# Destination-to-source messages scattered to their sorted place, loaded in order, and worked on three batches at a time

## The diff under test

`s2d_sort_pass` appends the source as a 65th column to each message and scatters the message itself, instead of the integer row, to the rank of its edge; its plain store of the messages falls away, and the buffer `back` has six turns. `sorted_order` takes the place of the second `prepare_order`: it loads the sorted messages with their keys in four pieces and reads the keys from them. `d2s_pass` takes the place of `pna_pass`: it loads the messages in order by plain DMA, so that GpSimd only scatters; buffers have two to four turns; TensorE runs two batches ahead, ScalarE scales the matmul results (eight instructions a batch), VectorE adds them over the whole batch (three instructions of 128x256), and in one turn the engines work on different batches.

```diff
--- before.py
+++ after.py
...
+def sorted_order(nc, S, K, name, rows, index, flags, counts):
...
+        by_batch = rows.rearrange("(b s) f -> b s f", s=BS)
+            @block.sync
+            def _(sp):
+                for k in range(TB):
+                    if k >= 2:
+                        sp.wait_ge(keys_taken, k - 1)
+                    sp.dma_start(piece[k % 2][:, :, :], by_batch[:, k * P:(k + 1) * P, :]).then_inc(loaded[k % 2], 16)
+                sp.wait_ge(cnt_made, 1)
+                for j, tile in enumerate((same, rcnt)):
+                    sp.dma_start(flags[j, :].rearrange("(b s) -> b s", s=BS), tile[:, :]).then_inc(stored, 16)
+                sp.wait_ge(stored, 32)
+                for k in range(TB):
+                    dve.wait_ge(loaded[k % 2], 16 * (k // 2 + 1))
+                    dve.tensor_copy(key[:, k * P:(k + 1) * P], piece[k % 2][:, :, D]).then_inc(keys_taken, 1)
+                dve.wait_ge(keys_taken, TB)
+                dve.wait_ge(sides_in, 32)
+                dve.tensor_tensor(same[:, 1:BS], key[:, 1:BS], key[:, 0:BS - 1], ALU.is_equal)
+                link(dve.tensor_tensor(same[:, 0:1], key[:, 0:1], left[:, :], ALU.is_equal))
+                dve.tensor_copy(inner[:, 0:BS - 1], same[:, 1:BS])
+                link(dve.tensor_tensor(inner[:, BS - 1:BS], key[:, BS - 1:BS], right[:, :], ALU.is_equal))
+                dve.scalar_tensor_tensor(end[:, :], inner[:, :], SKIP, key[:, :], ALU.mult, ALU.add).then_inc(end_made, 1)
+                link(dve.tensor_tensor_scan(local[:, :], same[:, :], K.ones[0:B, 0:BS], 0.0, ALU.mult, ALU.add))
+                dve.tensor_tensor_scan(unbroken[:, :], same[:, :], K.ones[0:B, 0:BS], 1.0, ALU.mult, ALU.mult
+                                       ).then_inc(ends_made, 1)
+                dve.wait_ge(ends_turned, 1)
...
-def pna_pass(nc, S, K, side, table, index, gather_fields, end_field, flags, counts, aggregates, other=None):
+def d2s_pass(nc, S, K, side, table, index, flags, counts, aggregates):
+    B, NG, NM, NR = S.B, 4, 3, 4
...
+        got = [sb(f"got{r}", [P, TB, DK]) for r in range(NG)]
+        fl, pen = many("fl", [P, 2, BS], NM), many("pen", [P, BS], NM)
+        msg, pair = many("msg", [P, BS], NM), many("pair", [P, BS], NM)
+        sums, tops, agg = sb("sums", [P, BS]), two("tops", [P, BS]), two("agg", [P, BS])
+        last_sum, last_top = sb("last_sum", [P, 1]), sb("last_top", [P, 1])
+        part = two("part", [P, 2, TB, D])
+        rows = [sb(f"rows{r}", [P, TB, DAW]) for r in range(NR)]
+        p_m = [ps(f"p_m{u}", [P, BS]) for u in range(2)]
+        p_o = [ps(f"p_o{u}", [P, 2, 2, 256]) for u in range(2)]
...
+                for h in range(B):
+                    pool.wait_ge(rows_made, h + 1)
+                    pool.nop(nofuse=True)
+                    for k in range(TB):
+                        pool.indirect_dma_start(aggregates, bass.IndirectOffsetOnAxis(index[:, h, k:k + 1], 0),
+                                                rows[h % NR][:, k, :], None, bounds_check=S.NP - 1, oob_is_err=False
+                                                ).then_inc(scattered[h % NR], 16)
+                for r in range(NR):
+                    pool.wait_ge(scattered[r], 16 * TB * len(range(r, B, NR)))
             @block.sync
             def _(sp):
+                for g in range(B):
+                    r, v, where = g % NG, g % NM, slice(g * BS, (g + 1) * BS)
+                    if g >= NG:
+                        sp.wait_ge(turned, g - NG + 1)
+                    sp.dma_start(got[r][:, :, :], table[where, :].rearrange("(k p) f -> p k f", p=P)
+                                 ).then_inc(loaded[r], 16)
+                    if g >= NM:
+                        sp.wait_ge(mean_made, g - NM + 1)
+                        sp.wait_ge(pen_made, g - NM + 1)
+                    sp.dma_start(fl[v][:, :, :], flags[0:2, where].partition_broadcast(P)).then_inc(flags_in[v], 16)
             @block.tensor
             def _(pe):
+                def messages(g):
+                    pe.wait_ge(loaded[g % NG], 16 * (g // NG + 1))
+                    if g >= 2:
+                        pe.wait_ge(x_made, g - 1)
+                    for k in range(TB):
+                        ins = pe.transpose(p_m[g % 2][0:D, k * P:(k + 1) * P], got[g % NG][:, k, 0:D], K.ident[:, :])
+                    ins.then_inc(turned, 1)
+                def products(g):
+                    u = g % 2
+                    pe.wait_ge(std_made, g + 1)
+                    if g >= 2:
+                        pe.wait_ge(rows_made, g - 1)
+                    for k in range(TB):
+                        o = p_o[u][:, k // 2, k % 2, 0:NS]
                         pe.matmul(o, agg[u][:, k * P:(k + 1) * P], side.mean_std[:, :], start=True, stop=False)
+                        ins = pe.matmul(o, tops[u][:, k * P:(k + 1) * P], side.max_min[:, :], start=False, stop=True)
+                    ins.then_inc(out_ready, 1)
+                messages(0)
+                messages(1)
+                for g in range(B):
+                    if g + 2 < B:
+                        messages(g + 2)
+                    products(g)
             @block.scalar
             def _(act):
+                def take(g):
+                    u, v = g % 2, g % NM
+                    act.wait_ge(turned, g + 1)
+                    if g >= NM:
+                        act.wait_ge(mean_made, g - NM + 1)
+                    act.activation(msg[v][0:D, :], p_m[u][0:D, :], ACT.Identity, bias=side.bias[0:D, 0:1])
+                    act.activation(msg[v][D:P, :], p_m[u][0:D, :], ACT.Square, bias=side.bias[0:D, 0:1])
+                def take_pairs(g):
+                    u, v = g % 2, g % NM
+                    act.activation(pair[v][0:D, :], p_m[u][0:D, :], ACT.Identity, bias=side.bias[0:D, 0:1])
+                    act.activation(pair[v][D:P, :], p_m[u][0:D, :], ACT.Identity, bias=side.nbias[:, 0:1], scale=-1.0
+                                   ).then_inc(x_made, 1)
+                    act.wait_ge(flags_in[v], 16 * (g // NM + 1))
+                    act.activation(pen[v][:, :], fl[v][:, 0, :], ACT.Copy, bias=-BIG, scale=BIG).then_inc(pen_made, 1)
+                def squares(g):
+                    act.wait_ge(mean_made, g + 1)
+                    act.activation(square[D:P, :], agg[g % 2][0:D, :], ACT.Square).then_inc(square_made, 1)
+                def roots(g):
+                    u = g % 2
+                    act.wait_ge(var_made, g + 1)
                     act.activation(agg[u][D:P, :], agg[u][D:P, :], ACT.Sqrt).then_inc(std_made, 1)
+                def scaled(g):
+                    u = g % 2
+                    act.wait_ge(out_ready, g + 1)
+                    if g >= 2:
+                        act.wait_ge(rows_made, g - 1)
+                    for j, by in enumerate((counts.amp, counts.ramp)):
+                        for k in range(TB):
+                            ins = act.activation(part[u][:, j, k, :], outs(u, j + 1)[:, k, :], ACT.Copy,
+                                                 scale=by[:, g, k:k + 1])
+                    ins.then_inc(part_made, 1)
+                act.wait_ge(init, 1)
+                for g in range(2):
+                    take(g)
+                    take_pairs(g)
+                for s in range(B + 2):
+                    if 1 <= s <= B:
+                        roots(s - 1)
+                    if s >= 2:
+                        scaled(s - 2)
+                    if s + 2 < B:
+                        take(s + 2)
+                    if s < B:
+                        squares(s)
+                    if s + 2 < B:
+                        take_pairs(s + 2)
             @block.vector
             def _(dve):
+                link = Chain(dve, own).link
+                def scans(g):
+                    u, v = g % 2, g % NM
+                    dve.wait_ge(x_made, g + 1)
+                    dve.wait_ge(flags_in[v], 16 * (g // NM + 1))
+                    dve.wait_ge(pen_made, g + 1)
+                    if g >= 2:
+                        dve.wait_ge(out_ready, g - 1)
+                    link(dve.tensor_tensor_scan(sums[:, :], fl[v][:, 0, :], msg[v][:, :], last_sum[:, 0:1],
                                                 ALU.mult, ALU.add))
+                    dve.tensor_copy(last_sum[:, :], sums[:, BS - 1:BS])
+                    link(dve.tensor_tensor_scan(tops[u][:, :], pen[v][:, :], pair[v][:, :], last_top[:, 0:1],
                                                 ALU.add, ALU.max))
                     dve.tensor_copy(last_top[:, :], tops[u][:, BS - 1:BS])
+                    dve.tensor_tensor(agg[u][:, :], sums[:, :], fl[v][:, 1, :], ALU.mult).then_inc(mean_made, 1)
+                    dve.wait_ge(mean_made, g + 1)
+                def variance(g):
+                    u = g % 2
+                    dve.wait_ge(square_made, g + 1)
```

(194 more changed lines are left out.)

72 lines of the change are left out of this document (9 added, 63 removed).

## What the kernel has to compute

```python
def _pna(x, recv, send, preW, preb, postW, postb, linW, linb):
    xt = x.reshape(n, T, FI)
    h = jnp.concatenate([xt[recv], xt[send]], axis=-1)
    m = jnp.einsum('etf,tfg->etg', h, preW) + preb
    cnt = jax.ops.segment_sum(jnp.ones((recv.shape[0],), m.dtype), recv, n)
    deg = jnp.maximum(cnt, 1.0)[:, None, None]
    mean = jax.ops.segment_sum(m, recv, n) / deg
    mean_sq = jax.ops.segment_sum(m * m, recv, n) / deg
    std = jnp.sqrt(jnp.maximum(mean_sq - mean * mean, 0.0) + 1e-05)
    has = (cnt > 0.0)[:, None, None]
    mn = jnp.where(has, jax.ops.segment_min(m, recv, n), 0.0)
    mx = jnp.where(has, jax.ops.segment_max(m, recv, n), 0.0)
    agg = jnp.concatenate([mean, mn, mx, std], axis=-1)
    amp = jnp.log(deg + 1.0) / AVG_LOG
    out = jnp.concatenate([agg, agg * amp, agg / amp], axis=-1)
    out = jnp.concatenate([xt, out], axis=-1)
    out = jnp.einsum('ntf,tfg->ntg', out, postW) + postb
    return out.reshape(n, T * FO) @ linW + linb
...
y_s2d = _pna(x, dst, src, ...)
y_d2s = _pna(x, src, dst, ...)
return y_self + (1.0 - a) * y_s2d + a * y_d2s
```

## Baseline

| | |
|---|---|
| time, median of 3 runs | 11935.28 us (11933.16 to 11935.51) |
| profiled execution: its time | 11929.75 us |
| profiled execution: span | 11928.2 us |
| busy in the span: PE, DVE | 7549.9 us (63%), 7495.4 us (63%) |
| busy in the span: ACT, GpSimd (POOL) | 3204.1 us (27%), 6866.9 us (58%) |
| mean granted TensorE clock | 0.721 |
| software DMA queue (indirect DMAs): packets, MB | 251408, 208.17 |
| first and last gather of the `d2s` pass start at | 2801.9 and 3978.2 us |

### Profiler output for the unedited kernel

How to read it: one execution, slowest core, us unless ns; L and a number is a source line. 1 busy time by engine, 2 the same in 40 slices (tenths; PEclk the granted TensorE clock), 3 DMA queues, 4 the chain that set the end, 5 groups by cost and what they waited for, 6 DMA issues and landing times. The chain is left out here.

```text
span 11928.2 us, 131415 instructions
## 1 busy us (share of the span) xinstructions
PE 7549.9 (63%) x34406; PEld 5549.6 (47%) x34406; DVE 7495.4 (63%) x18794; ACT 3204.1 (27%) x5974; POOL 6866.9 (58%) x6374
## 2 busy tenths in 40 slices
PE   3556666664555674332655555558888888887776
PEld 2445555553444452221542222236666566665665
DVE  6978888885666783221973333336666777776665
ACT  0122222222333341000220000016565433332111
POOL 0067777775777205777017777760000677776777
PEclk8777777776666896555666666668888999996555
DMA  5334432221222582111442222222222222232222
GB/s 196 110 116 122 122 109 74 74 72 57 64 63 62 186 303 86 32 33 36 169 141 34 32 34 34 33 43 110 107 108 104 71 69 69 70 71 66 73 75 67
DMA packets 740737, 1042.75 MB, mean 87 GB/s; under 512 B 296012, under 2 KB 435323, under 8 KB 732884
## 3 DMA queue, kind: packets, MB, share of 16 engines
q1 hardware_dynamic: 431188, 598.10, 16.3%
q0 software_dynamic: 251408, 208.17, 8.7%
q10 hardware_dynamic: 57600, 230.22, 4.8%
HBM read 625.43 MB, written 436.10 MB: 89 GB/s over the span
## 5 line engine op out<-in xcount | busy, mean ns | idle before, releaser
L1512 PE MATMUL s2d_p_row<-s2d_at,s2d_hot_turned 128*128 128x208 f16 x3136 | 554.2, 366 | 771.8 <-DVE s2d_found L1676 771.6
L1407 POOL DMA_INDIRECT s2d_ends<-h,index_a x784 | 811.5, 1035 | 238.8 <-issue 238.2
L1884 POOL DMA_INDIRECT m_got<-ends,index_a x784 | 751.0, 958 | 238.8 <-issue 220.2
L1512 PEld LDWEIGHTS s2d_p_row<-s2d_at,s2d_hot_turned 128*128 128x128 f16 x3136 | 419.6, 139 | 880.8 <-issue 445.4
L2299 POOL TENSOR_TENSOR v_hx<-v_x,weights_bias 128x1024 f32<-128x1024 f32 x50 | 117.5, 2350 | 1146.5 <-DMA out_nodes<-v_ob 1137.4
L1315 POOL DMA_INDIRECT gcn_got<-scaled,index_a x392 | 376.9, 962 | 675.3 <-POOLq L64 556.2
L1873 POOL DMA_INDIRECT base<-m_rows,m_target x392 | 655.6, 1672 | 123.7 <-issue 118.9
L1994 DVE TENSOR_TENSOR m_m<-m_p_m,m_got 128x64 f32<-128x64 f32 x98 | 22.0, 225 | 1031.0 <-DMA m_got<-ends,index_a 1031.0
L1941 PE MATMUL m_p_o<-weights_sum_w,m_tot 16*128 16x64 f32 x784 | 187.1, 415 | 647.4 <-ACT m_tot L1968 647.4
L2240 DVE SCALAR_TENSOR_TENSOR v_g<-v_elu_low,v_elu_high 128x512 f32<-128x512 f32 x400 | 351.0, 898 | 347.5 <-ACT v_elu_high L2237 292.9
L1933 PE MATMUL m_p_tot<-m_same,m_factors 128*16 128x512 f32 x784 | 562.4, 885 | 10.6 <-DVE m_factors L2026 9.4
(11 more groups left out here) (515 smaller groups left out, 23497.9 us busy)
## 6 DMA issues: line engine op xcount, KB each, us to landing
hx<-v_hx ACTq DMA_DIRECT2D x50, 1152.0 KB
s2d_fl<-flags_a SPq DMA_DIRECT2D x98, 512.0 KB
d2s_fl<-flags_b SPq DMA_DIRECT2D x98, 512.0 KB, 3.8
tx<-v_tx ACTq DMA_DIRECT2D x50, 528.0 KB
agg_a<-zeros POOLq DMA_DIRECT2D x25, 1040.0 KB, 41.4
agg_b<-fill_b SPq DMA_DIRECT2D x25, 1040.0 KB, 5.4
o_ga<-agg_a SPq DMA_DIRECT2D x50, 520.0 KB
o_gb<-agg_b SPq DMA_DIRECT2D x50, 520.0 KB
```

The costliest lines, as they stand in the source:

```text
L1407: pool.indirect_dma_start(ends[g % NG][:, k, j, :], None, table, slots_of(index, j, g, k)).then_inc(gathered[g % NG][k], 16)
L1512: ins = pe.matmul(p_row[:, i, 0:S.HI], hot_turned[u][:, j, k * P:(k + 1) * P], at[u][:, w, j, :], start=(w == 0 and j == 0), stop=(w == 1 ...
L1884: pool.indirect_dma_start(got[g % NG][:, k, j, :], None, ends, slots_of(index, 1 - j, g, k)).then_inc(gathered[g % NG], 16)
```

## Measured

Change in run time: -1.4%.

The kernel after the change takes 11771.17 us (median of 4 runs, 11752.24 to 11773.5), against 11935.4 us before (4 runs): ratio 0.9859, 95% interval 0.9842 to 0.9876. That is 164 us less, where 405 were forecast.

A forecast was written before the change was run, and what follows sets the result against it. The prediction took GpSimd's gathers and scatters to bound the destination-to-source pass. From 11935 us, 460 less in that pass and 60 more in the order stage gave 11535 us; it stated 11530 us, range 11440 to 11630.

The forecast's parts named there:

- GpSimd bounds the pass before, and the gathers go: Destination-to-source pass: GpSimd's gathers and scatters set its about 1203 us; without gathers, four scatters need about 4.8 us a batch.
- With three batches in flight these overlap; a turn becomes about 7.4 us: Destination-to-source pass: the engines' work overlaps across batches, so the pass takes about 740 us, 460 less.
- TensorE's 7.8 us a batch: Destination-to-source pass: time TensorE's matmuls took per batch before the change, used as its load in the forecast turn.
- TensorE's matmuls should shrink if denser work lifts the clock: Destination-to-source pass: matmuls, 7.8 us a batch before, should get shorter at a higher clock; no size given.
- the stated range: Whole kernel: forecast time between 11440 and 11630 us.
- The order stage, +60 us: Order stage: loading 13 MB of messages to read the keys takes about 68 us, some 60 more than before.
- The scatter of whole messages costs the first pass nothing: Source-to-destination pass: as many indirect DMAs, 260-byte rows scatter at 1005 ns against 1085 for 16-byte rows; nothing moves.
- The way to a slower end: Both passes and order stage: 235 us more scattering, 10 us turn, 100 us key loads give about 12070 us; slower 0.04.

## Afterwards

### Why the prediction was wrong

**What set the outcome.** The kernel became faster because plain loads in order took the place of GpSimd's gathers: with the scattered, ordered messages and the engines otherwise as before, a turn of the destination-to-source pass (one batch of 512 edges) took 9.76 us, against 12.09 us before, and the kernel 11699.86 us. It became faster by only 164 us because the new engine order made a ring: TensorE's queue has the transposes of a later batch behind the products (the matmuls with the folded weights) that wait for ScalarE's square root, and ScalarE, after that root, cannot go on to its next batch without the transposes. With TensorE's order alone changed (transposes three batches ahead of the products instead of two) the turn fell from 10.19 to 6.26 us and the kernel to 11371.42 us, ratio 0.9537 (0.9521 to 0.9553) against 0.9859 (0.9842 to 0.9876) for the change.

**GpSimd bounds the pass before, and the gathers go: right in the main.** Its wait for VectorE's rows in front of the scatters rose from 162.3 to 601.5 us, and the turn fell. GpSimd was not the only bound, as those 162.3 us show: with its gathers taken away and the engines as before, the turn fell by 2.33 us, to the 9.76 us of the chain of ScalarE and VectorE.

**"With three batches in flight these overlap; a turn becomes about 7.4 us": this step failed.** The work was about right: ScalarE measured 603 us in a stretch of 987 us that holds about 97 turns, or 6.2 us a turn (forecast 6.9), VectorE 5.8 (6.6). TensorE's 7.8 us a batch was no busy time, since it adds up rows whose instructions overlap: before, TensorE was busy 613 of 1173 us, 6.3 us a turn. The mistake was to add up each engine's work and let the buffers stand for the overlap. Buffers do not change the order in which an engine's work is written: TensorE waited only 4.1 us in the whole pass for loaded messages, but ran the transposes of batch g + 3 behind the products of batch g, and ScalarE takes batch g + 3 right after the root of batch g. So in one turn the products (4.95 us), the transposes with their handoff (0.63) and ScalarE's way to the next root and products (4.65) followed each other, 10.23 us. The pass took 1019 us instead of 740, and gained 180 us instead of 460. With the transposes one batch earlier the overlap did come, ScalarE being busy 590 of 607 us.

**"TensorE's matmuls should shrink if denser work lifts the clock": did not happen, and it cost.** The products' matmuls took 538 and 477 ns, against 524 and 485 before, at a granted clock of 0.66. In the ring TensorE stands idle 4.69 us ahead of each batch of products; most of these then start 0.64 us apart per pair of records at a granted clock of 0.50, the 1.2 GHz level, and only the last 0.33 us apart at 1.00, the 2.4 GHz level. The Trainium skill says in "TensorE: Matmul & The Clock Gate", section "What's actually happening": "the default state is throttled, and activity releases the throttle." The trace agrees: three extra matmuls a batch in TensorE's idle time, whose result nothing uses, raised the granted clock to 0.87 and took the turn to 9.11 us, the kernel to 11645.93 us, with the order of the work unchanged.

The clock was thus a term of the ring; the order was the ring. Where the products ran at the fast level throughout in that kernel (2.70 us), a turn took 7.99 us: the ring alone is 0.6 us longer than the forecast turn, and the slow level adds the other 2.2 us. Had the clock risen all the way, the kernel would by an estimate (98 x 2.24 = 220 us less) have come near 11550 us, within the stated range, with the overlap still missing. With the ring cut by the earlier transposes the slow level cost nothing: a turn took 6.23 us with products of 5.28 us as with products of 2.70.

**The order stage, +60 us: right in kind, too large.** The stretch that holds it grew by 33.9 us. The loads of 13 MB ran from 2763.3 us to the last copy of keys at 2817.3 us, 13 MB in 54 us or about 240 GB/s, not the 193 GB/s that the forecast took from a fill of 1040 KB in 5.4 us. What else differs between the two order stages was not taken apart.

**The scatter of whole messages costs the first pass nothing: right.** 1089 ns against 1085 a scatter, and the gathers of that pass start 2058 us apart, first to last, before and after.

**The way to a slower end** (dearer scatters, a turn of 10 us, 100 us for the loads): its turn came true, its other two terms did not, so it ended faster. Some 28 us of the gain between the two profiled executions fell in later stages with unchanged code; the four runs of the kernel after spread over 21 us, and the cause was not isolated.

### What to carry to other kernels

Before summing engine loads for a pipelined pass, write out each engine's queue for one turn and follow the waits around: if engine A's work for a later batch stands behind work that waits for engine B, and B needs that later batch to go on, the turn is the length of the ring, however many buffers there are. In the profile it shows as two engines with long waits for each other and none near full; move the item that is ready early in front of the one that waits. Test a data-path change and a reordering of engines apart: here the first carried the gain and the second, as first written, took part of it back.

### What the runs showed of the hardware

Work that nothing uses made a kernel faster: three spare matmuls a batch in TensorE's idle time raised the granted clock in the pass from 0.66 to 0.87 and gave ratio 0.9766 against 0.9859 without them. Indirect scatters of 128 rows cost GpSimd the same for 16-byte and 260-byte rows (1085 and 1089 ns).

ScalarE's eight scalings of 128x64 take 329 ns each by the profile, but 1.74 us together, so each overlaps the one before by (8 x 329 - 1740) / 7 = 127 ns. The Trainium skill, "ScalarE: Activation LUTs", in the section "What ACT_TABLE_LOAD costs", gives 186 + 0.833 N ns for an instruction with immediate operands, about 93 ns more for each pointer operand, and an overlap of about 93 ns between instructions back to back. By an estimate from these figures a scaling, whose one pointer operand is its scale, takes 332 ns at N = 64: the trace agrees with that, and its overlap is larger.
